# Ring blocks of two key pairs closed ahead of the third's, earlier key transfers, ScalarE key roots

### What does this kernel compute?

```python
x = x + cross_attention(layernorm(x), ctx, mask)   # 16 heads of 16, 4096 keys
x = x + recurrent(layernorm(x))                    # gated state, scanned over 256 rows
x = x + experts(layernorm(x))                      # 8 experts, the best 2, and a shared one

# cross_attention, for every head
k, v = ctx @ Wkv + bkv
p = softmax(q @ k.T / 4)                           # needs the row maximum of the scores
out = (p @ v) @ Wout + bout

# recurrent, for every head: k is divided by its own length
k = k / max(norm(k), 1e-12)
rho = (1 - sigmoid(Wl * mean(k) + bl)) * sigmoid(Wg * mean(k) + bg)
S = rho * S + (1 - rho) * outer(v, k);  y = q @ S
```

### What does the change do?

- The list of ring events is closed behind the first two pairs, so that no group of events mixes pair 1 with pair 2. The last pieces of keys are (pair 0, chunks 6 and 7) and (pair 1, chunks 4 to 7).
- 37 ring events stand ahead of the loop instead of 43; `AHEAD` is gone. The loop's events are dealt out as first, second and third, the third between the two weighings. In the set-up, two events stand between the two halves of a chunk's key projection.
- Pair 2's first half of keys is sent ahead of pair 0's `max_rows`.
- `x` and `Wq` are sent once the key weights have landed; 20 warming matmuls at the start instead of 36; 14 instead of 6 behind the affinities.
- The root of the key lengths is a Sqrt on ScalarE and a reciprocal on VectorE, with a small Sqrt and a small Exp placed ahead of and behind it, instead of a power on GpSimd.
- In the scans, GpSimd weighs the third block, and the orders of VectorE and TensorE follow.

```diff
--- before.py
+++ after.py
-PIECES = [(0, 0, 2), (1, 0, 2), (0, 2, 4), (1, 2, 4), (0, 4, 6), (1, 4, 6), (0, 6, 7), (0, 7, 8), (1, 6, 8)]
+PIECES = [(0, 0, 2), (1, 0, 2), (0, 2, 4), (1, 2, 4), (0, 4, 6), (0, 6, 8), (1, 4, 6), (1, 6, 8)]
 FILLS = [(p, lo, lo + NCH // 2) for p in range(len({i for i, _, _ in PIECES}), PAIRS) for lo in (0, NCH // 2)]
...
-    units = [(p, kc, qt) for p, lo, hi in PIECES + FILLS for kc in range(lo, hi) for qt in range(NQ)]
     events = []
-    for k in range(0, len(units), 3):
-        mine = units[k:k + 3]
-        events.append(("both", *mine[0]))
-        if len(mine) > 1:
-            events.append(("one", *mine[1], 0))
-        if len(mine) > 2:
-            events.append(("both", *mine[2]))
-        if len(mine) > 1:
-            events.append(("one", *mine[1], 1))
+    for fills in (PIECES, FILLS):
+        units = [(p, kc, qt) for p, lo, hi in fills for kc in range(lo, hi) for qt in range(NQ)]
+        for k in range(0, len(units), 3):
+            mine = units[k:k + 3]
+            events.append(("both", *mine[0]))
+            if len(mine) > 1:
+                events.append(("one", *mine[1], 0))
+            if len(mine) > 2:
+                events.append(("both", *mine[2]))
+            if len(mine) > 1:
+                events.append(("one", *mine[1], 1))
     return events
...
-EARLY = {(3, 0): 2, (3, 1): 2, (4, "keys"): 2, (4, 0): 2, (4, 1): 2, (5, "keys"): 2, (5, 0): 2, (5, 1): 2, (6, "keys"): 3, (6, 0): 2, (6, 1): 2,
-         (7, 0): 3, (7, 1): 3, (8, 0): 2, (8, 1): 3, (9, 0): 3, (9, 1): 2}
-AHEAD = 4
-BEFORE_LOOP = sum(EARLY.values()) + AHEAD
+EARLY = {(3, 0): 2, (3, 1): 2, (4, "keys"): 2, (4, 0): 2, (4, 1): 2, (5, "keys"): 2, (5, 0): 2, (5, 1): 2, (6, "keys"): 2, (7, "keys"): 2,
+         (6, 0): 2, (6, 1): 2, (7, 0): 2, (7, 1): 2, (8, 0): 2, (8, 1): 2, (9, 0): 3, (9, 1): 2}
+BEFORE_LOOP = sum(EARLY.values())
 DOUBLES = STEPS // 2
...
         mine, done = rest[done:upto], upto
-        first, second = mine[:-1], mine[-1:]
+        first, second, third = mine[:1], mine[1:2], mine[2:]
         if d % HALF_PAIR == 1 and HALF_PAIR < d < DOUBLES:
             second = second + [("turn", d // HALF_PAIR - 1)]
-        table.append((first, second))
+        table.append((first, second, third))
     return table
...
 LOOP = loop_table()
-EVENTS = MAXIMA[:BEFORE_LOOP] + [e for first, second in LOOP for e in first + second]
+EVENTS = MAXIMA[:BEFORE_LOOP] + [e for parts in LOOP for e in sum(parts, [])]
 LAST_OF = {p: max(n for n, e in enumerate(EVENTS) if e[0] != "turn" and e[1] == p) for p in range(PAIRS)}
...
-WARM = {"start": 36, "acc": 2, "mean": 5, "turned": 2, "gates": 6, "scan": 4, "y": 2, "ln3": 3}
+WARM = {"start": 20, "acc": 2, "mean": 5, "turned": 2, "gates": 14, "scan": 4, "y": 2, "ln3": 3}
 WEIGHT = (0, 0, 1, 1)
...
         carry = sb("carry", [H, 1])
+        scrap = sb("scrap", [P, 1])
         bc = sb("bc", [P, 3 * D + 4 * H])
...
             sp.dma_start(wkv_sb[:, :, 0:D], wkv_v[:, :, 0:D]).then_inc(sem("wk_loaded"), 16)
+            sp.wait_ge(sem("wk_loaded"), 16)
             sp.dma_start(x_sb[:, :, :], x.rearrange("(q p) d -> p q d", p=P)).then_inc(sem("x_loaded"), 16)
-            sp.wait_ge(sem("wk_loaded"), 16)
             load_chunk(1)
...
             load_chunk(7)
-            for i in range(3, len(PIECES)):
+            for i in (3, 4, 6, 5, 7):
                 piece(i)
             third_slot_rows()
+            fill(2, 0)
             max_rows(0)
-            fill(2, 0)
             fill(2, 1)
...
             inverse_root(2, NQ)
-            pool.wait_ge(sem("v_parts"), 2)
-            pool.tensor_tensor(sm["rn"][:, :], sm["v"][:, :], mhalf[:, 0:1].broadcast_to([P, NQ * H]), ALU.pow).then_inc(sem("key_roots"), 1)
-
...
             front_keys()
+            weight(1)
+            weight(2)
             front_queries()
-            weight(1)
             inverse_root(3, 1)
...
-            def project_keys(c):
+            def project_keys(c, between):
                 pe.wait_ge(sem("ctx_highs"), c + 1)
...
                     m.then_inc(sem("k_proj"), 1)
+                    if g == 0:
+                        between()
...
+
+            def early_events(where):
+                nonlocal made
+                for _ in range(EARLY.get(where, 0)):
+                    ring_event(made)
+                    made += 1
+
...
                 for k in keys_at(c):
-                    project_keys(k)
-                if keys_at(c):
-                    for _ in range(EARLY.get((c, "keys"), 0)):
-                        ring_event(made)
-                        made += 1
+                    project_keys(k, lambda: early_events((k, "keys")))
                 if c == 1:
...
                         project_values(c - LAG, pair)
-                        for _ in range(EARLY.get((c, pair), 0)):
-                            ring_event(made)
-                            made += 1
-            for _ in range(AHEAD):
-                ring_event(made)
-                made += 1
+                        early_events((c, pair))
             for d in range(DOUBLES + 2):
-                first, second = LOOP[d]
+                first, second, third = LOOP[d]
                 if d < DOUBLES:
...
                     weigh(2 * d - 2)
+                for _ in third:
+                    ring_event(made)
+                    made += 1
+                if 1 <= d <= DOUBLES:
                     weigh(2 * d - 1)
...
             mix(1)
+            keep_warm(WARM["scan"], 0)
+            mix(2)
             pe.wait_ge(sem("state_masked"), 1)
...
             pe.matmul(ps[:, 4, 0:P], state[:, 0, :], qF[:, 0, :], start=False, stop=True, skip_group_check=True)
-            mix(2)
-            keep_warm(WARM["scan"], 2)
             mix(3)
...
             act.dma_start(cols[:, :], bias_cols).then_inc(sem("cols_loaded"), 16)
+            act.wait_ge(sem("wk_loaded"), 16)
             act.dma_start(wq_sb[:, :, :], Wq.rearrange("(c p) n -> p c n", p=P)).then_inc(sem("wq_loaded"), 16)
-
-            act.wait_ge(sem("wk_loaded"), 16)
             copy(wkv[0][:, :, 0:D], wkv_sb[:, :, 0:D]).then_inc(sem("wkv_high"), 1)
...
+            act.activation(scrap[:, :], ident[:, 0:1], ACT.Sqrt)
             for n, t in enumerate((OWN, 0)):
...
                 act.activation(ksq[:, t, :], ps[:, 5 + t, 0:D], ACT.Square).then_inc(sem("k_squared"), 1)
+            act.wait_ge(sem("v_parts"), 2)
+            act.activation(sm["t"][:, :], sm["v"][:, :], ACT.Sqrt).then_inc(sem("key_roots"), 1)
+            act.activation(scrap[:, :], ident[:, 0:1], ACT.Exp)
             for t in (OWN, 0):
...
                         key_low(k, 0)
+                        for _ in range(EARLY.get((k, "keys"), 0)):
+                            ring_event(made)
+                            made += 1
                         key_low(k, 1)
-                if keys_at(c):
-                    for _ in range(EARLY.get((c, "keys"), 0)):
-                        ring_event(made)
-                        made += 1
                 if c == 0:
...
             dve.wait_ge(sem("key_roots"), 1)
+            chain(dve.reciprocal(sm["rn"][:, :], sm["t"][:, :]))
             chain(root_step(sm["rn"][:, :], sm["v"][:, :], sm["t"][:, :]))
...
             dve.tensor_tensor(half(sm["kscale"], 0), half(sm["kscale"], 0), ps[:, 7, 3 * P:3 * P + H], ALU.mult).then_inc(sem("front_scale"), 1)
+            scan(2)
             dve.wait_ge(sem("rho_turned"), 2)
...
                 dve.tensor_tensor_scan(since[:, g, :], ps[:, 6, g * P:(g + 1) * P], zeros[:, :], 1.0, ALU.mult, ALU.add).then_inc(sem("since_done"), 1)
-            scan(2)
-            weight(2)
+            scan(3)
             dve.wait_ge(sem("state_made"), 1)
...
                               ALU.mult).then_inc(sem("state_masked"), 1)
-            scan(3)
             weight(3)
```

### What does the profiler show before the change?

One profiled execution on the slowest core, in us unless ns is written; L12 is line 12 of the kernel. 1 busy time (PEld: TensorE's weight loads), 2 busy tenths in 40 slices (PEclk: granted clock), 3 DMA queues, 4 the chain that ended last, 5 costly groups with the idle time before them and its releaser, 6 DMA issues.

```text
span 326.4 us, 5874 instructions; the slowest of 8 cores (322.7 to 326.4 us)
## 1 busy us (share of the span) xinstructions
PE 280.9 (86%) x2401; PEld 173.1 (53%) x2401; DVE 213.3 (65%) x329; ACT 173.6 (53%) x219; POOL 43.5 (13%) x54
## 2 busy tenths in 40 slices
PE   7989999798717997998897999988988999967996
PEld 2569767466504554555453555545554455546454
DVE  0675777767846588688886888866878622428561
ACT  2456443222104477587775787766877697423142
POOL 8404521000000000000000000004000300164100
PEclk9999999979965599899999999998999799995999
DMA  5844712151076056145443382460320193000000
GB/s 161 255 129 128 230 30 81 49 96 34 0 113 83 14 84 97 28 70 98 78 81 38 61 135 52 51 96 2 60 80 2 45 278 117 1 2 1 0 2 16
DMA packets 15899, 24.32 MB, mean 75 GB/s; under 512 B 7616, under 2 KB 11392, under 8 KB 14432
## 3 DMA queue, kind: packets, MB, share of 16 engines
q1 hardware_dynamic: 15456, 23.68, 34.1%
q10 hardware_dynamic: 416, 0.26, 0.4%
HBM read 10.60 MB, written 0.13 MB: 33 GB/s over the span
## 4 chain that ended last, share of the span: by engine, by line
PE 67%; DVE 20%; issue 4%; ACT 3%; POOL 2%; SPq 2%; DMA 2%; POOLq 0%; DVEq 0%; ACTq 0%
PE ps L607 19%; PE ps L549 12%; PE ps L592 11%; DVE pm L1039 9%; PE ps L543 7%; PE ps L531 6%; DVE pm L1042 5%; PE ps L613 4%; PE ps L507 2%; PE ps L813 2%; POOL sm_rn L472 2%; DMA kslot<-kp 2%; DVE dec L1188 1%; ACT pT L915 1%; PE ps L824 1%
## 5 line engine op out<-in xcount | busy, mean ns | idle before, releaser
L915 ACT ACTIVATE pT<-ps 128x1024 f32<-128x1024 f32 x128 | 124.3, 1022 | 57.2 <-PE ps L592 57.0
L1039 DVE TENSOR_REDUCE pm<-ps 128x2 f32<-128x1024 f32 x85 | 103.9, 1222 | 29.2 <-PE ps L549 29.0
L549 PE MATMUL ps<-kslot,qall 64*128 64x512 f32 x256 | 73.5, 460 | 26.8 <-DVE pm L1039 13.2
L607 PE MATMUL ps<-pT,vall 128*17 128x256 f32 x1024 | 72.0, 401 | 0.3 <-ACT pT L915 0.3
L1042 DVE TENSOR_REDUCE pm<-ps 128x1 f32<-128x512 f32 x86 | 58.9, 684 | 16.9 <-PE ps L549 16.9
L592 PE MATMUL ps<-qall,kslot 64*128 64x256 f32 x512 | 65.8, 323 | 0.7 <-ACT pT L915 0.7
L592 PEld LDWEIGHTS ps<-qall,kslot 64*128 64x128 f32 x512 | 48.2, 199 | 31.6 <-issue 20.5
L549 PEld LDWEIGHTS ps<-kslot,qall 64*128 64x128 f32 x256 | 35.9, 203 | 40.7 <-DVE pm L1039 16.7
L607 PEld LDWEIGHTS ps<-pT,vall 128*17 128x17 f32 x1024 | 24.1, 99 | 29.4 <-issue 11.4
L847 ACT ACTIVATE vall<-ps 128x512 f32<-128x512 f32 x16 | 9.9, 618 | 35.1 <-PE ps L543 35.1
L429 POOL MEMSET starts<- 128x512 f32 x1 | 0.5, 525 | 161.9 <-DMA kslot<-kp 161.9
(11 more groups left out here) (207 smaller groups left out, 235.9 us busy)
## 6 DMA issues: line engine op xcount, KB each, us to landing
kslot<-kp SPq DMA_DIRECT2D x72, 128.0 KB, 4.3
ctx_raw<-in_ctxT SPq DMA_DIRECT2D x8, 512.0 KB, 4.2
kslot<-kp SPq DMA_DIRECT2D x42, 64.0 KB, 2.5
gu<-in_guT SPq DMA_DIRECT2D x1, 2304.0 KB, 12.9
wd<-in_downT SPq DMA_DIRECT2D x1, 1152.0 KB, 15.4
wkv_sb<-in_Wkv SPq DMA_DIRECT2D x2, 256.0 KB, 5.7
kslot<-kslot SPq DMA_DIRECT2D x2, 256.0 KB, 5.6
qall<-mt SPq DMA_DIRECT2D x32, 1.0 KB, 2.0
```

Source lines behind the costliest of these rows:

```text
L549: return pe.matmul(ps[:, bank, :], qall[rows, p, qt::NQ], kslot[p % SLOTS][rows, kc * CH:(kc + 1) * CH], start=True, stop=True)
L607: m = pe.matmul(ps[32 * i:32 * i + HD + 1, 7, (p % 2) * T:(p % 2 + 1) * T], vall[:, 2 * p + g, 2 * u + j, :], pT[s % 4][:, i, :], start=u ...
L915: act.activation(pT[s % 4][:, :, :], ps[:, 2 * (s % 2):2 * (s % 2) + 2, :].rearrange("p a (j t) -> p (a j) t", j=2), ACT.Exp, scale=SCALE) ...
L1039: dve.tensor_reduce(pm[:, p % 2, :, qt, kc], ps[:, 4:6, :], AX.X, ALU.max).then_inc(sem("ring_read"), 1)
```

### What were the times without the change?

| what | value |
|---|---|
| time, median of 3 runs | 328.68 us (328.32 to 330.19) |
| the profiled execution: its own time, its span | 328.12 us, 326.4 us |
| PE busy, DVE busy, ACT busy | 280.9, 213.3, 173.6 us |
| chain that ended last: PE, DVE | 67%, 20% |
| L1039 DVE, reading a `both` block | x85, mean 1222 ns |
| L1042 DVE, reading a `one` block | x86, mean 684 ns |
| L915 ACT, exponentials | x128, mean 1022 ns |
| idle of PE before L549 (ring blocks) | 26.8 us, 13.2 of it for DVE L1039 |
| granted TensorE clock, 90 to 130 us; 130 to 170; 170 to 210 | 0.74; 0.96; 1.00 |
| first load of a function table on ACT | 1.28 us |
| first ctx_high ready (ACT); first key projection (PE) begins | 8.98 us; 12.04 us |
| the last eight value projections (chunks 4 to 7, two each) begin | 63.91 us |
| transfer of `max_rows`, from issue to landing | median 2.0 us |
| scores of the first pair begin; last weighing ends | 100.10 us; 278.78 us |

### Faster or slower?

Run time went down by 4.8%.

The changed kernel takes 313.19 us (median of 4 runs, 311.21 to 314.12) against 328.50 us for the kernel before (4 runs): ratio 0.9521, 95% interval 0.946 to 0.9582. It is 15.3 us faster, where 25 were forecast, and 1.2 us above the stated range. In some executions the cores of one die show a lower granted clock and take longer; the ratios leave these out, the medians do not.

What follows compares the result with a forecast made beforehand. The prediction took a wait ahead of the loop, the loop's pace and a chain of small steps behind it as bounds; savings of 15.5 + 2.8 + 3.5 + 2 + 1.5 = 25.3 us gave about 303.5 us, range 296 to 312.

Steps and rivals of the forecast that it cites:

- Fewer warming matmuls and later transfers of `x` and `Wq` save 2.8 us at the start: At the start: 36 warming matmuls end at 12.4 us, the first operand is ready at 8.98; 20 save 2.8 us.
- The middle: Ahead of the loop: no wait for pair 2's keys and six events moved into the loop save 15.5 us.
- events between the halves of key projections: Ahead of the loop: they fill waits for VectorE and save an estimated 3.5 us over four chunks.
- the last eight value projections: Ahead of the loop: with two events each they take some 2.3 us apiece, 18.5 us against 35.6.
- the wait for pair 0's maximum rows: Ahead of the first scores: 2.46 us to issue and some 2 to land, put at 1.5 us of waiting.
- The loop, a net gain of 2 us: In the loop: a third event between the weighings cuts the price of three-event doubles, net gain 2 us.
- six events more: In the loop: three-event doubles become 48% instead of 37%, costing up to 7 us at the old price.
- VectorE did not come to pace the loop: Rival, in the loop: VectorE holds up every double, 27 us more, about 331 us; chance of slower 0.02.
- The tail, 1.5 us: Behind the loop: the 5.43 us root falls under 1 us, a table load and 14 warming matmuls follow; 1.5 us saved.

### Why was the prediction wrong in size?

The measured 15.3 us have two main causes, each measured by itself, and one loss. First, the loop starts sooner, because TensorE no longer waits ahead of it for pair 2's keys. The list closed behind the first two pairs and those keys sent sooner, alone, took the kernel before from 328.19 to 319.22 us. With the six ring events moved into the loop and the new pieces too, the first scores began at 84.3 us instead of 100.5, but the loop grew by 9.0 us and the kernel took 320.48, no less. Second, the third ring event of a double, placed between the two weighings, shortens the loop: alone it took 7.7 us off the loop of the kernel before (322.99 us in all), and dealing a double's events out as before in the changed kernel (two ahead of the second scores, the last behind them, none between the weighings) made the loop 10.7 us longer and the time 322.83 us. The first without the second gives half the gain. The loss is the start: with its old order and its 36 warming matmuls the changed kernel takes 309.97 us, 3.2 less.

What moving the six events adds is not shown. The closed list with the earlier keys and the third event's place, and 43 events still ahead of the loop, was not run. An estimate from the two single runs, first scores at 92.9 us, a loop of 173.9 - 7.7 us and the old tail of 47.7, adds up to 306.8 us; it supposes that the two gains add. The same three medians of the changed kernel add up to 308.1 us, and with its start put back to 306.4.

- **Fewer warming matmuls and later transfers of `x` and `Wq` save 2.8 us at the start. This step failed.** The prediction compared the end of the warming matmuls, 12.4 us, with the first operand, ready at 8.98, and looked no further than chunk 0. The first key projection did begin at 10.05 instead of 12.04 us on core 6. But chunk 1, now on the way together with `x` and `Wq`, was used by ScalarE at 15.56 us instead of 11.15. ScalarE evacuates chunk 0's keys only behind chunk 1 in its own order, so TensorE stood idle for 5.36 us and began chunk 1 at 18.68 instead of 15.57 us. The granted clock of that stretch fell to 0.76 from 1.00 (12 to 26 us), and the 12 matmuls took 5.47 us instead of some 3.0. Over the eight cores the key projection of chunk 1 began between 14.2 and 19.6 us, with the old start order between 15.1 and 16.2. The first scores followed it: at 80.9 to 85.2 us on the three cores that began it before 15.5, at 85.7 to 89.5 on the others. The metric is the slowest core, and there the loss is 3.2 us; in the median core's span it is 1.1. From 2.8 us saved to 3.2 us lost makes 6.0 of the 10 us that the forecast missed, with the reserve that the intervals of the two kernels overlap.
- **The wait for ScalarE's table load was not seen.** On that engine the issue of `Wq` now stands between the wait for the key weights and the first function, and the first table load, 1.28 us, runs at 7.03 us behind both instead of at 1.8 us under the wait: chunk 0's high part is ready 0.9 us later although the weights landed sooner.
- **The middle, 15.5 us and 3.5 us more from events between the halves of key projections.** The mechanism was right; measured with the old start, it brought the first scores forward by 16.2 us, not 19. The events between the halves did their part: the last eight value projections began at 60.4 us in the median core instead of 64.4. They took 19.3 us and not 18.5. The mis-sized term is the wait for pair 0's maximum rows, put at 1.5 us: it is 3.4 us in the median core of the changed kernel and 3.8 with the old start, since they queue behind pair 2's keys. With the maximum rows sent ahead of those keys again it is 0.95, and the kernel takes 308.10 us.

The start at core 6, before and then after (columns: us, busy us of PE, its loads, DVE, ACT, POOL with counts, granted clock, DMA share, GB/s):

```profile
0.00:12.00 12.00, 10.22 (x35) 4.10 (x36) 3.22 (x7) 3.71 (x4) 10.16 (x14) 1.00 0.64 193
12.00:26.00 14.00, 12.75 (x64) 10.11 (x63) 9.19 (x17) 8.21 (x13) 1.78 (x2) 1.00 0.63 184
```

```profile
0.00:12.00 12.00, 8.99 (x27) 3.87 (x28) 2.72 (x4) 2.86 (x3) 9.92 (x13) 1.00 0.52 128
12.00:26.00 14.00, 7.82 (x25) 5.77 (x24) 7.56 (x16) 5.65 (x8) 0.71 (x1) 0.76 0.68 188
```

- **The loop, a net gain of 2 us.** Measured: 1.7 us in the median, from two larger terms, each underestimated: six events more, dealt out as before, cost 9.0 us where up to 7 were said (11.5 against the loop of 173.9 us with only the list closed and the keys sent sooner), and the third event's place is worth 10.7. VectorE did not come to pace the loop: from 120 to 220 us it was busy for 80.4 us before and 85.5 after, TensorE for 88.3 and 93.2.
- **The tail, 1.5 us.** Measured: 0.85 us on the slowest core, 1.0 in the median. The gates were ready 13.1 us behind the last weighing instead of 17.2, but the 14 warming matmuls ran on to 282.2 us, 4.7 us behind the gates, so that the first decay row came no sooner: 17.64 us behind the last weighing, 17.29 before. What is saved lies behind it, from the first decay row to the end: 29.1 us instead of 30.3. Core 6 is one of five cores with a tail of 46.7 to 46.9 us; on the other three it takes 45.2, 2.5 us less than before. They part in the stretch with the affinities and the 14 warming matmuls, where the granted clock was 0.83 on core 6 and 1.00 on core 1 (columns as above, core 6 and then core 1):

```profile
272.00:282.00 10.00, 7.63 (x60) 4.74 (x59) 3.66 (x16) 6.18 (x15) 0.63 (x1) 0.83 0.01 2
```

```profile
273.00:283.00 10.00, 7.62 (x73) 5.20 (x71) 4.61 (x17) 6.17 (x15) 0.63 (x1) 1.00 0.01 2
```

The affinities take 1.86 us on core 6 and 1.17 on core 1, the 14 matmuls 4.13 and 3.20, which makes the 1.6 us between the two tails. Whether fewer of them would save more was not tried.

### What carries over to other kernels?

A transfer moved behind a wait still has to travel: ask what it will then share the way with, and follow the second and third operand, not only the first, on the slowest core. Work that is moved out of a wait into a loop should stand there so that the engine that frees its buffer has time between two uses: with the old placing this kernel gave back 9.0 of 16.2 us. In a queue that issues at 0.6 us a transfer, the few small ones that TensorE is about to need go ahead of the large ones that it needs later.

### What did the runs show of the hardware?

- The first table load of ScalarE did not wait where only a wait stood between the last DMA issue and the first function: it ran at 1.82 us, and the function at 7.41, when its weights had landed. Where a DMA issue stood between that wait and the function, the load ran behind both, at 7.03 us (core 6, before and after).
- The switch of tables behind the Sqrt cost 1.31 us on ScalarE here, from the Sqrt's end at 273.40 us to the next function at 274.71, and the load's own row is 1.28 us. The Trainium skill, "ScalarE: Activation LUTs", section "What ACT_TABLE_LOAD costs", gives about 1,283 ns for the load, which the trace confirms, and about 1,380 ns for a drain beside it, of which this trace shows nothing.
- Chunk 1, 512 KB, landed in 3.7 us when `Wq` and `x`, sent at 1.29 and 1.80 us, had all but landed at its issue (within 0.9 us), and in 8.6 us with them sent just ahead of it (core 6). How much it lost differed from core to core with the same code: ScalarE used it between 11.07 and 16.45 us, before the change between 10.08 and 13.39.
- In the first 16 us from the first scores on, the granted clock was 0.76 before and 0.81 after (medians of the cores; means of the levels 1.2 and 2.4 GHz as shares of 2.4), but from 0.57 to 0.89 on the single cores of the changed kernel. TensorE had waited there for the maximum rows, 1.4 to 3.7 us, and the longer wait did not go with the lower clock (2.13 us and 0.57 on core 1, 3.73 and 0.81 on core 6). With the maximum rows sent first the wait was 0.2 to 0.4 us and the clock 0.89 to 1.00. With the old start it was 0.57 in the median, and TensorE was busy for 163.8 us in the loop instead of 161.8 with the same instructions.
